# A vision block with a state-space mixer and routed experts on one core: moving the split of the experts' weights from the mixer to the shared tiles

**Profiler page.** How to read it: one execution, slowest core, us unless ns; L and a number is a source line. 1 busy time by engine, 2 the same in 40 slices (tenths; PEclk the granted TensorE clock), 3 DMA queues, 4 the chain that set the end, 5 groups by cost and what they waited for, 6 DMA issues and landing times. The chain is left out here.

```text
span 1320.6 us, 29071 instructions
## 1 busy us (share of the span) xinstructions
PE 1178.8 (89%) x9822; PEld 1011.7 (77%) x9823; DVE 808.0 (61%) x1531; ACT 686.9 (52%) x1256; POOL 543.1 (41%) x547
## 2 busy tenths in 40 slices
PE   2698888898888898888768999999999999999997
PEld 1476777777677677677657899889999999999886
DVE  6577878888888888878836764333333333333331
ACT  2465655666654666655416775444444444444441
POOL 0333444433434433434400775144555455555420
PEclk9888888998888998888858999999999999999998
DMA  5111022222022222021212653122322232222324
GB/s 165 41 57 42 33 72 73 73 72 68 10 65 72 72 72 67 6 71 49 64 32 82 201 195 118 49 45 48 48 48 49 48 49 48 48 48 52 58 27 160
DMA packets 61989, 88.99 MB, mean 67 GB/s; under 512 B 8882, under 2 KB 52578, under 8 KB 61874
## 3 DMA queue, kind: packets, MB, share of 16 engines
q1 hardware_dynamic: 44290, 65.64, 15.4%
q0 software_dynamic: 17072, 20.61, 9.7%
q10 hardware_dynamic: 576, 2.09, 0.4%
HBM read 56.41 MB, written 26.88 MB: 63 GB/s over the span
## 5 line engine op out<-in xcount | busy, mean ns | idle before, releaser
L324 PE MATMUL bank<-scratch,ffn_lo 128*128 128x256 f16 x1008 | 276.9, 275 | 0.0
L1378 ACT ACTIVATE scratch<-bank 128x512 f32<-128x512 f32 x220 | 130.8, 594 | 262.3 <-PE bank L324 248.8
L1424 DVE SCALAR_TENSOR_TENSOR scratch<-scratch 128x512 f16<-128x512 f32 x220 | 151.9, 694 | 171.1 <-ACT scratch L1383 171.1
L322 PE MATMUL bank<-scratch,ffn_hi 128*128 128x256 f16 x880 | 241.3, 274 | 7.0 <-DVE scratch L1417 7.0
L322 PE MATMUL bank<-ffn_hi,scratch 128*128 (+1 forms) x880 | 240.6, 273 | 1.8 <-DVE scratch L1432 1.8
L323 PE MATMUL bank<-scratch,ffn_hi 128*128 128x256 f16 x880 | 241.3, 274 | 0.0
L323 PE MATMUL bank<-ffn_lo,scratch 128*128 (+1 forms) x880 | 240.6, 273 | 0.0
L324 PE MATMUL bank<-ffn_hi,scratch 128*128 (+1 forms) x880 | 240.5, 273 | 0.0
L1345 POOL DMA_INDIRECT h_sum<-scratch x78 | 127.2, 1631 | 197.2 <-DVE scratch L1439 185.3
L322 PE MATMUL bank<-scratch 128*128 128x256 f16 (+3 forms) x512 | 153.8, 311 | 26.6 <-PEq L179 24.0
L323 PE MATMUL bank<-scratch 128*128 128x256 f16 (+3 forms) x512 | 154.4, 310 | 0.0
(11 more groups left out here) (222 smaller groups left out, 2630.8 us busy)
## 6 DMA issues: line engine op xcount, KB each, us to landing
scratch<-in_x SPq DMA_DIRECT2D x16, 768.0 KB, 5.8
scratch<-in_w_ffn SPq DMA_DIRECT2D x16, 640.0 KB, 4.3
ffn_lo<-in_w_ffn SPq DMA_DIRECT2D x16, 512.0 KB, 4.8
h_sum<-ffn_lo SPq DMA_DIRECT2D x16, 256.0 KB, 4.2
x_rows<-ffn_lo SPq DMA_DIRECT2D x16, 256.0 KB, 4.3
scratch<-x_rows SPq DMA_DIRECT2D x16, 256.0 KB
scratch<-h_sum SPq DMA_DIRECT2D x16, 256.0 KB, 2.9
ffn_hi<-scratch SPq DMA_DIRECT2D x8, 448.0 KB, 6.2
```

The costliest lines, as they stand in the source:

```text
L322: pe.matmul(out, a[0], b[0], start=start, stop=False, skip_group_check=True)
L324: return pe.matmul(out, a[1], b[0], start=False, stop=stop, skip_group_check=True)
L1378: A(hs[n % 2], H[n][:, :], ACT.Silu, scale=inv1).then_inc(s_silu, 1)
L1424: STT(hT[r][1][:, c, :], hs[n % 2].rearrange("p (c t) -> p c t", c=2), S_FH, hT[r][0][:, c, :], ALU.mult, ALU.subtract).then_inc(s_hl, 1)
```

**Starting point.**

- time, median of 3 runs: 1323.64 us (1323.29 to 1325.81)
- the profiled execution: 1322.46 us, span 1320.6 us
- TensorE busy: 1178.8 us (89%)
- VectorE busy: 808.0 us (61%)
- ScalarE busy: 686.9 us (52%)
- GpSimd busy: 543.1 us (41%)
- mean traffic of DMA: 67 GB/s, 88.99 MB

**Computes.**

```python
h = _L0_tok_ref(x, scharr)                                  # 16 images of 256 x 256
h = h + _mamba3_forward(_layernorm(h), w_in, w_out, dt_bias, D)
h = h + _L0_ffn_ref(_layernorm(h), shared_w1, shared_w2, experts_w1, experts_w2, gate_w)

# _L0_ffn_ref, tokens T = 4096, width 256, hidden 1024, 8 experts
shared = silu(x @ shared_w1.T) @ shared_w2.T
gates  = softmax over the two largest of x @ gate_w.T, zero elsewhere
selected = sum_e gates[:, e] * (silu(x @ experts_w1[e].T) @ experts_w2[e].T)
return shared + selected
```

**Modification.**

`NRES` goes from 5 to 8, so all eight experts' units are split late, and `NEARLY` is 1. Each image's slice in the mixer is then 1 x 4096 / 16 = 256 columns (128 KB) instead of 1024 (512 KB). The 16 slices of the shared tiles are 8 x 4096 / 16 = 2048 columns each (1024 KB) instead of 1280 (640 KB). Their number and places in the program are unchanged, as are all products. The buffers of the mixer that lie in the room of units not yet split begin at unit 1 instead of unit 4.

```diff
-NRES = 5
+NRES = 8
 NFIRST, NSPLIT = 13, 16
 NHALF = 2 * NX
 NEARLY = 1 + NE - NRES
```

**Effect.** New time over old: 1.0040, so close to no change.

The changed kernel takes 1329.58 us (median of 7 runs, 1327.51 to 1331.52) against 1323.64 us for the kernel before in the same comparison (7 runs, 1320.31 to 1325.81): ratio 1.0040, 95% interval 1.0025 to 1.0054, so 5.3 us slower (3.3 to 7.1; the ratio is the comparison's own estimate and not the quotient of the medians, which lie 5.9 us apart). A second comparison of the same two kernels gave 1.0025 (1.0011 to 1.0040), 3.3 us. The loss is small and clear of noise: 3 to 5 us.

A forecast was written before the change was run, and what follows sets the result against it. It took the mixer to be held by GpSimd's wait for the shifted x and the loss to lie in the first splitting tiles behind the routing: 1323.6 - 1.5 + 2.9 = 1325.0 us, range 1316.5 to 1331.

The forecast's parts named there:

- the mixer would give back almost nothing: Mixer: VectorE loses 0.78 us an image, 12.4 us over 16, but little reaches the end; GpSimd waits for shifted x.
- credit: Mixer: the part of VectorE's saving counted as reaching the end, 0.1 us an image, 1.5 us in all.
- The saving of 12.4 us: Mixer, strongest rival: VectorE's order sets the period, 12.4 us come off against 2.9 us, time 1314.1 us; no chance of its own.
- TensorE's wait for the low half of x would grow behind the routing: Shared tiles right behind the routing: TensorE already waits 1.81 us for this VectorE operation, so longer splits are not hidden.
- the first two splitting tiles would hand on about 2.5 to 3 us: Shared tiles behind the routing: longer splits and transfers not hidden in the first two splitting tiles; 2.9 us in the sum.
- the steady tiles would hide the longer splits and transfers: Steady shared tiles: VectorE's 3.00 us wait for TensorE hides 1.55 us more splitting and 2.1 us more transfer a tile.
- The sum: Whole kernel: 1323.6 us less 1.5 us from the mixer plus 2.9 us from the shared tiles, 1325.0 us.
- no change: Whole kernel: time within 0.2% of the kernel before, chance 0.42, against faster 0.26 and slower 0.32.
- six steady tiles that lose 1 us each: Steady shared tiles, slower case: 3.00 us don't cover later transfer and longer split, about 1 us more each, 1331 us.

**Why the prediction was right, and which terms were mis-sized.**

The changed kernel is 0.25% to 0.40% slower in two comparisons, 3.3 to 5.3 us. The main cause is the place to which the splits went. In the first tile that splits, right behind the routing (VectorE's choice of experts), VectorE has two late splits on its chain ahead of the low half of x that TensorE needs next, and TensorE waited 1.81 us for it already before the change. The change made these two splits 4.48 us long instead of 2.88 us, and TensorE's wait 3.41 us; it made the transfers for the next tile's two splits larger as well. With the tiles' part of the change alone the kernel lost 0.28%; with the mixer's part alone, 0.01%; and with the same splits begun one tile later it was 0.30% faster than before the change.

- **That the mixer would give back almost nothing: right, credit too high.** The prediction held that VectorE's 0.8 us an image lie beside the chain, since GpSimd waits there for a transfer issued ahead of the weight slice, and credited 0.1 us an image, 1.5 us in all, a size that stands on no row. The trace has 0.2 us less between split and GpSimd's start in the image read; the mixer's part timed alone has 0.1 us more, with an interval of 1.5 us less to 1.9 us more. More than half of what VectorE saved came back as a wait that the prediction had not seen: a little behind the split VectorE waits for TensorE, 2.2 us in all images together before and 8.9 us after (8.8 to 10.9 us in the six traces with 256 columns an image, 2.2 and 2.6 us in the two with 1024). The saving of 12.4 us that would have come off had VectorE's order set the mixer's period is ruled out.
- **That TensorE's wait for the low half of x would grow behind the routing: right.** It went from 1.81 to 3.41 us; the 1.60 us are twice the growth of one split (1484 to 2285 ns, 0.80 us, or 1.04 ns for each of 768 columns). The Trainium skill ("Vector Engine (DVE) Microarchitecture Reference", section 5.2) gives 1.0417 ns a column for built-in operations with one or two sources, measured on 32-bit integer streams. An estimate by it is 0.80 us for 768 columns, and the trace agrees: 0.80 us.
- **That the first two splitting tiles would hand on about 2.5 to 3 us: the size a little low, and right in part by luck.** From the start of the second tile (the first that splits) to the base add of the third it took 37.87 us before and 41.15 us after: 3.3 us, where the sum used 2.9 us. The prediction counted longer splits and transfers only. In the trace 1.60 us are the longer wait, and 1.7 us are the fourth tile at a lower granted clock, which the prediction did not have. What it did have, the second of the two tiles, lies hidden behind that: VectorE's last split of it ended 3.6 us later than before, counted from the second tile's start (734.57 + 1.49 - 705.20 = 30.86 us before, 742.45 + 2.29 - 710.29 = 34.45 us after). Of these, 2.15 us are the later arrival of its second slice (ScalarE starts on it 28.07 us after that mark before the change and 30.22 us after it), 0.64 us ScalarE's longer copy and 0.80 us VectorE's own split. Its slices are fetched only once the first tile's base has been added and stored. With the first tile's splits put back to their old length, TensorE's first wait was 1.80 us again, but a wait of 3.22 us stood ahead of the next tile, behind 2.23 us in which ScalarE waited for the larger slices (2158 columns there, a little more than the 2048 of the change). So undoing the growth of the first tile alone uncovers the second; the second alone was not undone.
- **That the steady tiles would hide the longer splits and transfers: right.** VectorE's wait for TensorE, 3.00 us a tile before, shrank to 0.5 to 1.4 us, and did not vanish: from the third tile's base add to the first sorted result it took 121.7 us before and after. The room is nearly used up: with the tiles' part alone TensorE waited 0.35 us in one of these tiles.
- **The sum.** It set 2.9 us of loss against 1.5 us of credit, so 1.4 us slower, and gave "no change" the largest chance. The tiles cost 3.3 us by the trace (3.7 us timed alone, 2.1 to 5.2) and the credit did not show. The term furthest off is the credit: it was taken from a wait that the smaller slice was thought to shorten in every image, and the timed part shows none of it, though its interval just reaches 1.5 us. What is left between 3.3 us and the 5.3 us of the first comparison lies within the intervals; the two traces put 3.2 us more into the mixer's end, but kernels with the very same mixer ended it anywhere from 690.1 to 693.7 us. That 1329.6 us fell inside the range of 1316.5 to 1331 us owes something to its width: its upper end was the price of six steady tiles that lose 1 us each, which did not happen.
- **What the lower clock cost is not a term of its own.** Behind the wait of 3.41 us the fourth tile ran in part at half the granted clock and took 12.6 us, where a tile takes 10.9 us. With the wait filled by matrix products without use, the clock stayed up and the time did not improve (0.42% slower than before the change): TensorE then waited 2.63 us for the next tile's x. The clock's loss and the second tile's late split lie side by side. In the changed kernel the low half of x of the fifth tile was made by 750.05 + 0.68 = 750.73 us, and TensorE turned to it at 751.17 us; with a fourth tile of 10.92 us it would have come at 749.49 us and waited. So without the lower clock only some 0.3 to 0.4 us would be saved, by an estimate from these times.

Open: with the splits begun one tile later the trace of the shared tiles shows 4.7 us less than the changed kernel up to the first sorted result, against 5.2 us expected, and the timing some 7 to 9 us less. That trace has 2 us less behind the last sorted result too, but no run tells why.

**What to carry to other kernels.**

Work moved off an engine that is some 80% busy gained nothing here; more than half of the time saved came back as that engine's wait for another (2.2 us in the mixer before, 8.9 us after): find the next wait behind the piece, and see who ends it. Work moved into a stretch "with room" is judged by its tightest tile, not by the mean; here two tiles behind a serial step had little or no room, six had 3 us each, and starting the work one tile later gained more than the change had cost. Where two successive tiles are tight, undoing the growth in the first showed no gain, so look at the wait behind the one that you repair.

**What the runs showed of the hardware that was not expected.**

A wait of 3.41 us in a TensorE that is otherwise full was followed by a lower clock in all three traces that have it (the changed kernel twice, and the one with the tiles' part alone). In the changed kernel the granted clock was 1.00 (2.4 GHz) up to the wait and then 0.50 (1.2 GHz) in these stretches, about a microsecond behind it, until it rose again (stretch; us, busy us of TensorE, its weight loads, VectorE, ScalarE, GpSimd, each with the number of operations that touch the stretch; granted clock, DMA share, GB/s):

```profile
738.60:740.00 1.40, 1.40 (x11) 1.11 (x11) 1.01 (x2) 0.80 (x1) 1.10 (x2) 0.76 0.91 332
740.00:741.00 1.00, 1.00 (x6) 0.73 (x5) 1.00 (x1) 0.49 (x1) 0.69 (x2) 0.50 0.88 276
741.00:742.00 1.00, 1.00 (x7) 0.67 (x6) 0.73 (x1) 1.00 (x1) 1.00 (x1) 0.50 0.05 11
743.00:744.00 1.00, 1.00 (x12) 0.90 (x10) 1.00 (x1) 1.00 (x2) 1.00 (x1) 1.00 0.03 2
```

Six or seven products touch a microsecond at the lower level and twelve a microsecond at the higher one, while TensorE counts as fully busy in both: the busy share hides it, and the count and the clock column show it. The slower tile cost 1.7 us more than its neighbours (12.60 against 10.92 us), about as much as the growth of the wait itself.

The length of the wait alone does not tell whether the clock falls. A wait of 2.63 us, in the run whose first wait was filled with products, was followed by a mean of 0.61 in the next 2.5 us; one of 3.22 us, in the run with the first tile's splits at their old length, by 1.00 in every stretch of the next 15 us, of which this is one:

```profile
749.00:751.00 2.00, 2.00 (x21) 1.79 (x19) 2.00 (x2) 1.89 (x3) 1.70 (x2) 1.00 0.39 128
```
